# A mixture-of-experts kernel with a running-sum layer: the mix of the first seven chunks moves to TensorE, with a sixth list of tiles and new orders

## The diff under test

For the first seven chunks (HEAD) the mix `cf0*h0 + cf1*h1 + om*x` is summed in PSUM by three matmuls with scaled identities, Tanh and the gate read it there, and the residual x is added in the turn by a second pair of matmuls. All seven chunks are handled ahead of the first tile, followed by 14 matmuls on the identity whose result is not used. A sixth early list (PHASE) is added. An expert's range of rows (CAP) is a power of two of rows, so that one register load gives both the row and, by a shift, the expert. ScalarE's step of a chunk is split into four parts, each with its own table of places. The clears of the experts' tails are spread over tiles 27 to 36. There are five weight buffers instead of four and four output buffers instead of two. GpSimd's order, and the places of loads and stores, are new.

```diff
@@ -28,9 +28,12 @@
 MAGIC = 1.5 * 2 ** 23
-CAP = NT + 1
-SPARE = E * CAP
-NROWS = (SPARE + E) * P
+CAP = 2 * NT
+SPARE = E * CAP - E
+NROWS = E * CAP * P
+XBITS = (CAP * P).bit_length() - 1
+assert 1 << XBITS == CAP * P and (E - 1) * CAP + NT + 1 <= SPARE
...
@@ -44,7 +47,7 @@
-PHASE = [2, 3, 4, 5, 6]
+PHASE = [2, 3, 4, 5, 6, 7]
...
+XR, WR, YR, GR, OR = 37, 5, 33, 4, 4
 SW = D + E + 1
+AHEAD = 3
 SR = 8
-S_AT = {6: 2, 7: 3, 8: 6, 9: 7, 10: 9, 11: 11, 12: 13, 13: 16, 14: 16, 15: 21}
-C_AT = {4: 3, 5: 6, 6: 10, 7: 14, 8: 18, 9: 21, 10: 25}
+S_AT = {7: 0, 8: 3, 9: 6, 10: 9, 11: 13, 12: 15, 13: 17, 14: 20, 15: 22}
+Q_AT = {7: 1, 8: 3, 9: 7, 10: 9, 11: 13, 12: 15, 13: 17, 14: 21, 15: 21}
+H_AT = {9: 1, 10: 1, 11: 4, 12: 8, 13: 11, 14: 13, 15: 15}
+T_AT = {8: 1, 9: 4, 10: 5, 11: 11, 12: 12, 13: 14, 14: 16, 15: 18}
+X_AT = {6: 6, 7: 6, 8: 9, 9: 13, 10: 13, 11: 17, 12: 17, 13: 26, 14: 28, 15: 28}
+C_AT = {5: 4, 6: 12, 7: 17, 8: 21, 9: 28, 10: 28}
 WTS_AT = 36
-TURN = {2: [0, 1], 3: [2, 3, 4, 5], 4: [6, 7]}
-Y_AT = [52, 52, 55, 57, 58, 58, 61, 63, 64, 64, 65, 65, 67, 69]
-Z_AT = [54, 56, 57, 60, 62, 63, 64, 64, 65, 68, 69, 70]
-O_AT = {0: 61, 1: 61, 2: 61, 3: 65, 4: 65, 5: 65, 6: 68, 7: 68, 8: 68}
-A_AT = [0, 0, 4, 6, 11, 16, 16, 18, 24, 28, 31, 35, 39, 43, 45, 51]
-EARLY = {16: [0], 17: [1], 40: [2], 42: [3], 44: [4], 45: [5], 47: [6], 58: [7]}
-P_AT = {0: 47, 1: 49, 2: 51, 3: 54, 4: 57, 5: 59, 6: 60, 7: 61, 8: 64, 9: 66, 10: 67, 11: 68}
+TURN = {1: [0, 1], 2: [2, 3], 3: [4, 5], 4: [6, 7]}
+HEAD = 7
+WARM0 = 14
+Y_AT = [53, 53, 55, 55, 56, 59, 61, 62, 63, 64, 65, 65, 67, 67, 69, 70]
+Z_AT = [55, 56, 57, 59, 60, 61, 63, 64, 65, 67, 68, 70]
+R_AT = [58, 59, 61, 62, 63, 65, 66, 67, 69]
+T0_AT = [27, 32, 32, 33, 35, 35, 35, 36]
+O_AT = {0: 61, 1: 62, 2: 62, 3: 66, 4: 67, 5: 68, 6: 68, 7: 69, 8: 70, 9: 70, 10: 70}
+A_AT = [0, 0, 1, 6, 8, 10, 18, 22, 24, 27, 31, 33, 36, 40, 47, 55]
+EARLY = {22: [0, 1], 24: [2, 3], 25: [4, 5], 30: [6], 31: [7, 8], 32: [9], 35: [10], 36: [11], 37: [12], 52: [13, 14], 56: [15], 57: [16], 61: [17], 63: [18, 19]}
+P_AT = {0: 53, 1: 54, 2: 56, 3: 57, 4: 59, 5: 60, 6: 61, 7: 63, 8: 64, 9: 66, 10: 67, 11: 69, 12: 70, 13: 70}
 POOL = []
 for _n, _s in enumerate([("S", b, k) for b in range(NB) for k in range(TOP * BATCHES[b])]):
     POOL += [("a", a) for a in range(NCH) if A_AT[a] == _n] + [("y", n) for n in EARLY.get(_n, [])] + [_s]
...
-            def clear_tails():
-                sp.wait_ge(tails_ready, 1)
-                for e in range(E):
-                    end, = load_value(ENG.SP, tails[0:1, e:e + 1], (e + 1) * CAP * P - P,
-                                      "an expert's rows end a tile ahead of the next expert's")
-                    sp.dma_start(xs_dram[bass.ds(end, P), :], blank[:, e, :]).then_inc(tail_clear, 16)
+            def clear_tail(e):
+                if e == 0:
+                    sp.wait_ge(tails_ready, 1)
+                end, = load_value(ENG.SP, tails[0:1, e:e + 1], (e + 1) * CAP * P - P,
+                                  "an expert's rows end a tile ahead of the next expert's")
+                sp.dma_start(xs_dram[bass.ds(end, P), :], blank[:, e, :]).then_inc(tail_clear, 16)
...
                 if n == START[p]:
-                    if p == NPH:
-                        clear_tails()
                     sp.wait_ge(list_ready, p + 1)
-                own_w, = load_value(ENG.SP, entry(p, n, 1), (E - 1) * WS,
-                                    "an expert's number, kept to E - 1 by a minimum on the chip")
+                at[n], = load_value(ENG.SP, entry(p, n), NROWS - P, "rows of a tile, counted on the chip")
+                own_w = expert_of(at[n]) * WS
...
             def store_o(d):
                 sp.wait_ge(o_ready, d + 1)
-                sp.dma_start(out[d * CH:(d + 1) * CH, :].rearrange("(k p) d -> p k d", p=P), o_sb[d % 2][:])\
-                    .then_inc(o_out[d % 2], 16)
-            ahead = 3
+                sp.dma_start(out[d * CH:(d + 1) * CH, :].rearrange("(k p) d -> p k d", p=P), o_sb[d % OR][:])\
+                    .then_inc(o_out[d % OR], 16)
+            ahead = AHEAD
...
+                for e in range(E):
+                    if T0_AT[e] == n:
+                        clear_tail(e)
...
@@ -475,29 +506,24 @@
                 act.wait_ge(w2_turned, e + 1)
                 act.activation(w2_all[:, e, 0:FF], turned(e)[:], ACT.Copy).then_inc(w2_moved, 1)
-            def step(i):
-                if i + 2 < NCH:
+            def head(i):
+                if i + 2 >= HEAD:
                     scale_h1(i + 2)
...
-            scale_h1(0)
-            scale_h1(1)
+            act.wait_ge(const, 4)
+            act.wait_ge(prep, 6)
+            for k, by in ((2, om[:, 0:1]), (0, cf[:, 0:1]), (1, cf[:, 1:2])):
+                act.activation(mix[k][:], ident[:], ACT.Copy, scale=by).then_inc(mix_ready, 1)
             tanh_v(0)
-            for i in range(6):
-                step(i)
-                for e in TURN.get(i, []):
-                    move_w2(e)
+            for i in range(HEAD):
+                head(i)
             move_x(0)
...
                 gelu(n)
                 if n >= 1:
                     move_y(n - 1)
-                for i in range(6, NCH):
-                    if S_AT[i] == n:
-                        step(i)
-                if S_AT[NCH - 1] + 2 == n:
-                    second(NCH - 1)
+                for i in range(HEAD - 1, NCH + 1):
+                    if H_AT.get(i + 2) == n and i + 2 >= HEAD + 2:
+                        scale_h1(i + 2)
...
         @block.tensor
         def _(pe):
-            pe.wait_ge(prep, 7)
-            pe.wait_ge(rw_in, 16)
-            pe.matmul(bank_r[:, 0:E], centre, rw_sb[:], start=True, stop=True).then_inc(rwc_ps, 1)
-            pe.wait_ge(prep, 8)
+            def sum_v(a):
+                if a == 0:
+                    pe.wait_ge(mix_ready, 3)
+                pe.wait_ge(h1_ready, a + 1)
+                at_least(pe, s_ready, a - 1)
+                pe.matmul(summed(a), mix[2][:], x_sb[:, a * CH:(a + 1) * CH], start=True, stop=False)
+                pe.matmul(summed(a), mix[0][:], h[a % 2][:, 0, :], start=False, stop=False)
+                pe.wait_ge(h2_ready, a + 1)
+                pe.matmul(summed(a), mix[1][:], h[a % 2][:, 1, :], start=False, stop=True).then_inc(vp_ready, 1)
             def turn_s(a):
-                pe.wait_ge(s_ready, a + 1)
                 at_least(pe, x2_ready, a - 1)
+                if a < 2:
+                    pe.wait_ge(s_ready, a + 1)
                 for i in range(2):
+                    if a < HEAD:
+                        pe.matmul(tiles_s[a % 2][:, i, 1:SW], x_sb[:, a * CH + i * P:a * CH + (i + 1) * P], cr[:],
+                                  start=True, stop=False)
+                    if i == 0 and a >= 2:
+                        pe.wait_ge(s_ready, a + 1)
                     last = pe.matmul(tiles_s[a % 2][:, i, 1:SW], s[a % 2][:, i * P:(i + 1) * P], cr[:],
-                                     start=True, stop=True)
+                                     start=a >= HEAD, stop=True)
                 last.then_inc(stok_ready, 1)
...
+            def warm(k):
+                for _ in range(k):
+                    pe.matmul(bank_z[1][:, 0:P], ident[:], ident[:], start=True, stop=True)
...
                 if n == START[phase_of(n)]:
                     pe.wait_ge(list_ready, phase_of(n) + 1)
-                e, = load_value(ENG.PE, entry(phase_of(n), n, 1), (E - 1) * WS,
-                                "an expert's number, kept to E - 1 by a minimum on the chip")
-                return e
+                at, = load_value(ENG.PE, entry(phase_of(n), n), NROWS - P, "rows of a tile, counted on the chip")
+                return expert_of(at) * WS
+            sum_v(0)
+            pe.wait_ge(prep, 7)
+            pe.wait_ge(rw_in, 16)
+            pe.matmul(bank_r[:, 0:E], centre, rw_sb[:], start=True, stop=True).then_inc(rwc_ps, 1)
+            sum_v(1)
+            pe.wait_ge(prep, 8)
             turn_s(0)
-            for a in range(1, 6):
+            sum_v(2)
+            for a in range(1, HEAD):
                 turn_s(a)
-                if a < 5:
-                    count(a - 1)
+                if a + 2 < HEAD:
+                    sum_v(a + 2)
+                for b in range(NB):
+                    if CE[b] == a - 1 and b not in C_AT:
+                        count(b)
                 for e in TURN.get(a, []):
...
             pe.wait_ge(bias_back, 16)
             pe.wait_ge(w2_moved, E)
+            warm(WARM0)
             turn_x(0)
...
                     .then_inc(t2_ready, 1)
-                dve.wait_ge(t2_ready, a + 1)
+                dve.wait_ge(t2_ready, a + 1 - HEAD)
                 dve.scalar_tensor_tensor(v[a % 2][:], xc, om[:, 0:1], t2[:], ALU.mult, ALU.add).then_inc(v_ready, 1)
             def mix_s(a):
                 xc = x_sb[:, a * CH:(a + 1) * CH]
                 dve.wait_ge(th_ready, a + 1)
```

(148 more changed lines are left out.)

2 lines of the change are left out of this document (1 added, 1 removed).

## The program it belongs to

```python
def attn(x, ...):                     # k[t] = sum over n of p*beta*gamma*SCALE * q**t, q = 1 - p*a
    out = irfft(rfft(x.T) * rfft(k))  # a causal convolution, that is two first-order recurrences
    return silu(out.T + x * omega)
x = layernorm(x + attn(x, ...))
logits = flat @ router_w.T + router_b
topk_vals, topk_idx = top_k(logits, 2)
topk_w = softmax(topk_vals)
for e in range(8):
    cw = sum(where(topk_idx == e, topk_w, 0.0))
    y = gelu(flat @ w1[e].T + b1[e]) @ w2[e].T + b2[e]
    out = out + y * cw[:, None]
out = layernorm(out + hidden) * ln_w + ln_b
x = layernorm(x + out)
```

## Baseline

| what | value |
|---|---|
| median of 3 runs | 281.25 us (281.23 to 283.19) |
| the profiled execution, its span | 281.75 us, 280.0 us |
| busy PE / DVE / ACT / POOL | 183.1 / 154.4 / 162.4 / 169.9 us |
| first tile's matmul, last tile's matmul begins | 45.8 us, 242.9 us |
| last answer issued | 251.4 us |
| GpSimd: 64 scatters, 71 answers, mean of one | 1002 ns, 980 ns, each with some 0.3 us of issue ahead |
| GpSimd: 16 and 17 power steps, mean of one | 851 ns, 1046 ns |
| granted clock of TensorE, 40 to 60 us and 150 to 175 us | 0.66, 1.00 |
| TensorE waits for rows (xs), 125 to 150 us | 8.7 us in 2 waits, the longest 8.1 us |
| TensorE waits for rows (xs), 200 to 245 us | 3.8 us in 2 waits |
| ScalarE waits for an output store | 4.6 us, once |

### Its profile

One profiled execution on the slowest core, in us unless ns is written; L12 is line 12 of the kernel. 1 busy time (PEld: TensorE's weight loads), 2 busy tenths in 40 slices (PEclk: granted clock), 3 DMA queues, 4 the chain that ended last, 5 costly groups with the idle time before them and its releaser, 6 DMA issues.

```text
span 280.0 us, 6216 instructions
## 1 busy us (share of the span) xinstructions
PE 183.1 (65%) x1451; PEld 173.1 (62%) x1451; DVE 154.4 (55%) x686; ACT 162.4 (58%) x646; POOL 169.9 (61%) x191
## 2 busy tenths in 40 slices
PE   0236635977697769999709999999799538810000
PEld 0225634876587769898709999989798438710000
DVE  5899999279899937149300000000684946796630
ACT  3332732686678756776506677667689538952320
POOL 6046674057888888777777777770486727563120
PEclk9999995599999989999977999999999876975555
DMA  5804745344375554777547777667686776532210
GB/s 121 347 14 113 186 115 150 94 125 123 84 212 157 147 162 119 205 188 206 157 113 216 220 206 231 195 207 224 197 271 187 223 222 177 145 99 81 56 45 11
DMA packets 37373, 44.44 MB, mean 159 GB/s; under 512 B 5603, under 2 KB 25323, under 8 KB 37083
## 3 DMA queue, kind: packets, MB, share of 16 engines
q1 hardware_dynamic: 33019, 35.16, 45.7%
q0 software_dynamic: 4320, 8.89, 9.0%
HBM read 31.99 MB, written 12.04 MB: 157 GB/s over the span
## 4 chain that ended last, share of the span: by engine, by line
PE 22%; DVE 18%; DMA 17%; POOL 12%; issue 11%; ACT 9%; SPq 6%; POOLq 0%; ACTq 0%; DVEq 0%
PE bank_z L573 9%; DMA xs<-slots_in 9%; PE bank_y L582 8%; POOL slots_in L373 6%; ACT gt L454 4%; DVE h L656 4%; POOL answers L382 3%; SPq L234 2%; PE bank_x L565 2%; POOL rs_a L392 2%; DMA yg<-answers 2%; DMA slots_in<-blank 2%; DMA out<-o_sb 2%; DMA slots_in<-xw,slots 1%; SPq L292 1%
## 5 line engine op out<-in xcount | busy, mean ns | idle before, releaser
L573 PE MATMUL bank_z<-xT_sb,w_now 128*128 128x128 f32 x568 | 84.5, 295 | 6.6 <-ACT xT_sb L447 6.4
L382 POOL DMA_INDIRECT answers<-y_sb,xs x71 | 69.6, 980 | 20.2 <-issue 15.2
L582 PE MATMUL bank_y<-w,gt 128*128 x568 | 80.4, 287 | 1.8 <-ACT gt L454 1.8
L454 ACT ACTIVATE gt<-bank_z,w_now 128x128 f32<-128x128 f32 x284 | 80.8, 375 | 0.0
L573 PEld LDWEIGHTS bank_z<-xT_sb,w_now 128*128 128x128 f32 x568 | 74.6, 205 | 9.1 <-ACT xT_sb L447 8.4
L373 POOL DMA_INDIRECT slots_in<-xw,slots x64 | 64.1, 1002 | 21.0 <-issue 16.6
L582 PEld LDWEIGHTS bank_y<-w,gt 128*128 128x128 f32 x568 | 72.7, 200 | 3.3 <-issue 2.4
L447 ACT ACTIVATE xT_sb<-bank_x 128x128 f32<-128x128 f32 x71 | 19.7, 277 | 48.6 <-PE bank_x L565 47.2
L866 DVE SCALAR_TENSOR_TENSOR z<-yg,wts,xw 128x128 f32<-128x128 f32 x32 | 9.9, 350 | 53.7 <-DMA yg<-answers 42.6
L402 POOL TENSOR_TENSOR rs_d<-ve_d,power 128x4 f32<-128x4 f32 x17 | 17.8, 1046 | 35.2 <-ACT sqz L470 19.5
L565 PE MATMUL bank_x<-ident,xs 128*128 128x128 f32 x71 | 20.9, 294 | 19.4 <-DMA xs<-slots_in 19.4
(11 more groups left out here) (122 smaller groups left out, 228.1 us busy)
## 6 DMA issues: line engine op xcount, KB each, us to landing
w_now<-in_w1b SPq DMA_DIRECT2D x71, 258.0 KB
xs<-slots_in SPq DMA_DIRECT2D x71, 64.5 KB
yg<-answers SPq DMA_DIRECT2D x16, 256.0 KB, 3.8
xb<-in_w2n SPq DMA_DIRECT2D x2, 1024.0 KB, 8.4
out<-o_sb SPq DMA_DIRECT2D x16, 128.0 KB, 1.9
x_sb<-in_xT SPq DMA_DIRECT2D x3, 512.0 KB, 7.2
answers<-y_sb,xs POOLq DMA_INDIRECT x71
slots_in<-xw,slots POOLq DMA_INDIRECT x64, 3.0
```

What stands on the lines that cost most here:

```text
L382: pool.indirect_dma_start(out=y_dram, out_offset=bass.IndirectOffsetOnAxis(ap=xs[n % XR][:].bitcast(i32)[:, D:D + 1], axis=0), in_=y_sb[n ...
L454: last = act.activation(gt[n % 2][:, cols], bank_z[n % 2][:, cols], ACT.Gelu, bias=w1_now[n % WR][:, FF + c:FF + c + 1])
L573: last = pe.matmul(bank_z[n % 2][:, cols], w1_now[n % WR][:, cols], xT_sb[n % 2][:], start=True, stop=True)
L582: pe.matmul(yb, gt[n % 2][:, c * P:(c + 1) * P], w2[:, bass.ds(e + c * P, P)], start=(c == 0), stop=False)
```

## Expected

Behind the first tile, GpSimd's one-by-one issues and waits holding TensorE bound the kernel. TensorE's 4 + 4 + 7 + 4 + 4 = 23 us, about 16 reaching the end, gave 265 us, range 257 to 275.

## On the chip

New time over old: 0.9076, so faster.

The kernel after takes 254.19 us (median of 4 runs, 253.61 to 256.23) and the kernel before 281.24 us (4 runs). The ratio is 0.9076, with a 95% interval of 0.8994 to 0.9158: 27.05 us faster. The forecast was 265 us with a range of 257 to 275.

A forecast was written before the change was run, and what follows sets the result against it.

The forecast's parts named there:

- 7 of the 23 us taken off for GpSimd: Whole kernel: GpSimd's queue, some 205 us, has less slack, so about 16 of TensorE's 23 us reach the end.
- closing stretch of 28 us: End of the kernel, after the last answer: near 28 us, expected to stay.
- The hole: GpSimd idle 11.97 us between 45.8 and 57.8 us, awaiting the seventh chunk's squares; routing that chunk in the head removes it.
- VectorE's pace of the head: Ahead of the first tile VectorE sets the pace; each chunk loses about 1.3 us there, some 8 us over six.
- The first tile 4 us earlier, near 42 us: End of the head: the seventh chunk takes back half of VectorE's 8 us saving, so the first tile starts 4 us earlier.
- The warming worth 4 us: First tiles on TensorE: warming matmuls spare the half clock, 2.07 us for eight matmuls against 0.95 later, about 4 us.
- the two terms together: Start of the tiles on TensorE: first tile 4 us earlier, plus about 4 us from warming matmuls sparing the half clock.
- 7 us at the last list: TensorE's 8.7 us wait, put down to eight tail clears (4.40 us round trip) and SyncE's issues; 7 us taken as gone.
- 4 us for the output buffers: Later tiles: four output buffers remove the wait for a store of 4.37 us, counted as 4 us.
- The fifth weight buffer: Tiles on TensorE: rows can be loaded a tile earlier, removing about 4 us of small waits.

The follow-up runs named there:

- its nearest neighbour with seven: The kernel after with ScalarE's four parts of a chunk done together where TensorE turns the chunk, except the last copy: 255.54 us (ratio 0.9101).

## Afterwards

### Why the prediction was wrong

The sign was right and the size was not: 16 us were forecast and 27.05 came, and 254.19 us lies below the range. The main cause of the measured gain, by the runs, is the seventh chunk ahead of the first tile, which takes an idle stretch of 12 us out of GpSimd's queue near 50 us. With six chunks there instead of seven (the later chunks' steps at their old places as well) the idle time was back at 12.21 us and the kernel took 271.17 us, against 255.54 us for its nearest neighbour with seven: 15.6 us. The sixth list (8.6 us) and the output buffers (6.6 us) follow.

- **7 of the 23 us taken off for GpSimd: this step failed.** The prediction summed 23 us of waits on TensorE and let only 16 reach the end, since GpSimd's queue of some 205 us had less slack. That queue, counted from the first scatter at 17.5 us, would end near 223 us, and with the closing stretch of 28 us the kernel near 251 us: the prediction's own numbers allowed more than the 23 us. Measured, the last answer begins at 226.8 us instead of 251.4. Without the deduction the forecast would have been 258 us, still 4 us above the measured time.
- **The hole had no term in the sum.** The prediction named it first, and then counted the seventh chunk only as a cost, half of 8 us of VectorE's time. Taken out again it costs 15.6 us. GpSimd does 135 indirect transfers, most at 0.96 us and 0.30 us apart, and from the hole to some 185 us the queue has no gap over 0.35 us in either kernel, so idle time ahead of that moves all of it. With the hole filled, 20 answers instead of 8 are out before the last scatter begins.
- **How much of the 15.6 us is the hole itself stays open.** That run kept the order of GpSimd made for seven chunks, and its tile 32 came at 150.0 us, later than before the change (136.3 us). Before against after, tile 32 comes only 3.0 us earlier and the last scatter 2.3 us later. An estimate from GpSimd's rows: with the 63 answers still to come that it had at 138.8 us before the change, 1.26 us apart, and 12 power steps at some 1.1 us among them, the last could not begin ahead of 230 us, 3 us later than it does in the kernel after. So the price is some 3 us by this estimate and 15.6 us by the run, and nothing tried decides between them.
- **VectorE's pace of the head: right.** With the mix put back on VectorE the first tile came 6.8 us later and the kernel took 261.11 us, 6.9 us more; the forecast had some 8 us of VectorE time for it.
- **The first tile 4 us earlier, near 42 us: wrong.** Its rows are turned at 47.0 us against 45.0 before. The 14 warming matmuls stand in front of it from 41.1 us on; without them it is turned at 42.3 us, 2.7 us earlier than before the change. The prediction credited the clock and forgot that the warming takes TensorE's time.
- **The warming worth 4 us: wrong in sign.** Without it the kernel took 251.42 us, 2.8 us less. The granted clock had fallen to 0.50 before it began, so nearly all of the warming's 5.9 us passed at that level. At tile 2 the kernel after is level with the kernel before (50.28 and 50.33 us), where the two terms together had promised 8 us.
- **7 us at the last list: the size about right, the mechanism half of it.** The forecast gave it to the clears of the experts' tails. They did end last before the change: the load of tile 33's rows was issued 7.0 us after the last scatter began, and 2.8 us after it once the clears were out of the way. But with five lists and the clears ahead of the last scatter the kernel still took 262.78 us, 8.6 us more: the tiles then wait for the scatters, and the sixth list gives them eight more tiles to do meanwhile.
- **4 us for the output buffers: too small.** With two of them the kernel took 260.82 us, 6.6 us more. The wait of 4.64 us stands in ScalarE's order ahead of the GELU, and the two tiles around it came 5 us further apart.
- **ScalarE's split steps** were given nothing; together again they took 1.35 us more, which is within what the times of one kernel differ.
- **The closing stretch of 28 us after the last answer: nearly right.** It fell from 28.6 to 25.5 us. In the trace before, VectorE waits 2.19 and 2.26 us for the last two loads of answers, which stand behind output stores in SyncE's order; in the trace after, all loads are issued by 229.3 us and there is no such wait. That is read from the traces and was not tried.

The parts undone one at a time add to 15.6 + 8.6 + 6.6 + 1.35 - 2.8 = 29.4 us, and to 36.3 us with the mix on VectorE, against 27.05 measured. They overlap: TensorE gives back part of an early lead when it catches up with the routing, and the price of the seventh chunk holds a mismatch of order that the kernel before did not have. The fifth weight buffer, which the forecast gave 4 us, and the single register load were not tried alone.

### What to carry to other kernels

Where one engine issues more than a hundred transfers in a fixed order, look first for the place where it idles early, even if the page shows the engine only 61% busy. Give that hole a term in the sum, and look for slack behind it: GpSimd's queue was full up to 189 us before the change, and then stood still for 9.69 us at a stretch. Add the queue up to see when it could end before taking anything off for it. Before warming TensorE ahead of a stage, compare when the data lands with the time that the warming takes at the low clock, and give a wait in an in-order queue the price of everything that stands behind it.

### What the runs showed of the hardware

Warming does not come for free and does not start warm. After a wait of 3.99 us with next to nothing to do, TensorE's granted clock was at 0.50 (1.2 GHz), and the 14 matmuls on the identity, which show as 28 instructions, took 5.9 us, with a median of 421 ns, where 275 ns is the median of the tiles' matmuls. Real work did the same job: without the warming the clock was back at 1.00 from 48 us, 1 us later than with it.

GpSimd's row of an indirect transfer ends long before its data has landed: it is busy 0.96 us for a scatter, while the median from issue to landing was 3.4 us. The Trainium skill, page "Perfetto Trace Analysis", section "DMA Instruction — SWDGE (GPSIMD)", says that the profiler's end of such an instruction is where the descriptors have been written, not where the data has moved; this trace agrees. So the busy time prices the place in GpSimd's queue, and whoever waits for the rows waits for the landing.
